# Written-out gathers turned into a loop, with their indices copied to a small tile, in a four-layer graph network

## The diff under test

The 84 gathers of a phase, which were 84 separate pieces of code, become a loop of 7 rounds of 12. The indirect DMA takes its indices from `ixb`, to which `indices` copies six columns before each sixth gather and waits for the copy; the wait on `agg_pe` is now against a value computed from the loop's register, and the other gathers increment `pool_nop`. The lookup's copies count one phase later in `pool_idx`, 2 for 1.

```diff
+            def gather(it, j, phase):
+
+                t = j + GU * it
+                b = j % GB
+                table = (0, 0, 3)[phase]
+                pool.wait_ge(S["agg_pe"], NT * phase + t + 1)
+                if b == 0:
+                    indices(table, it, j, (1, 3, 4)[phase])
+                else:
+                    pool.sem_inc(S["pool_nop"], 1)
+                pool.indirect_dma_start(out=gat[:, b, :], out_offset=None, in_=U[0:NP * (R0, R0, R1)[phase], :],
+                                        in_offset=bass.IndirectOffsetOnAxis(ap=ixb[:, j:j + 1], axis=0)).then_inc(g_in[b], 16)
+
             def gathers(phase):
-
-                table = (0, 0, 3)[phase]
-                for t in range(NT):
-                    pool.wait_ge(S["agg_pe"], NT * phase + t + 1)
-                    pool.indirect_dma_start(out=gat[:, t % GB, :], out_offset=None, in_=U[0:NP * (R0, R0, R1)[phase], :],
-                                            in_offset=bass.IndirectOffsetOnAxis(ap=ix[:, table, t:t + 1], axis=0)).then_inc(g_in[t % GB], 16)
+                with pool.Fori(0, NT // GU) as it:
+                    for j in range(GU):
+                        gather(it, j, phase)
...
             def lookup(it, first):
                 for j in range(2):
-                    indices(1, it, GB * j, 1)
+                    indices(1, it, GB * j, 2)
```

## The computation

```python
def _rgcn_conv(x, src, dst, etype, W, root, b):
    seg = dst * num_rel + etype
    sums = jax.ops.segment_sum(x[src], seg, num_segments=num_nodes * num_rel)
    cnt = jax.ops.segment_sum(ones, seg, num_segments=num_nodes * num_rel)
    mean = (sums / jnp.maximum(cnt, 1.0)[:, None]).reshape(num_nodes, num_rel, -1)
    return jnp.einsum('nri,rio->no', mean, W) + x @ root + b
```

## Baseline

| | |
|---|---|
| median of 3 runs | 2529.6 us (2529.05 to 2537.34) |
| the profiled execution | 2529.05 us, its span 2527.2 us |
| granted TensorE clock, mean | 0.871 of full speed |
| busy: PE, DVE, ACT, POOL | 2107.1, 1233.4, 696.8, 769.2 us |
| gathers of the message phases (L474) | 252, 248.3 us busy, 985 ns each |
| the chain of waits: PE L1480 | 12% of the span |
| the chain of waits: landing of these gathers | 2% of the span |

### One profiled run, no edit

The page is one execution under the profiler, slowest core; times in us unless marked ns, Lnnn a source line. Parts: engine busy times, 40 slices in busy tenths (PEclk is TensorE's granted clock), DMA queues, the critical chain, the costliest instruction groups (busy, mean ns, idle before and its releaser), DMA issues.

```text
span 2527.2 us, 34593 instructions
## 1 busy us (share of the span) xinstructions
PE 2107.1 (83%) x10546; PEld 1787.6 (71%) x10547; DVE 1233.4 (49%) x2010; ACT 696.8 (28%) x899; POOL 769.2 (30%) x689
## 2 busy tenths in 40 slices
PE   3999889989997799689999999859988576487775
PEld 3999875468886685389899999845475465456665
DVE  5741222244433352435555555432244799557995
ACT  1222220022221110035445544430021254113442
POOL 0001765600017626312222222016500164002554
PEclk9999899989998799899999999979988756785555
DMA  3456547824454248547787877658700121001111
GB/s 106 153 181 178 156 132 246 266 81 145 145 153 133 68 153 269 175 151 252 255 263 264 259 252 258 226 174 281 247 32 0 49 72 62 28 7 59 63 57 41
DMA packets 206658, 384.94 MB, mean 152 GB/s; under 512 B 19347, under 2 KB 174373, under 8 KB 206590
## 3 DMA queue, kind: packets, MB, share of 16 engines
q1 hardware_dynamic: 173934, 253.16, 30.6%
q0 software_dynamic: 31216, 128.89, 16.5%
q10 hardware_dynamic: 1440, 1.97, 0.2%
HBM read 295.56 MB, written 88.39 MB: 152 GB/s over the span
## 4 chain that ended last, share of the span: by engine, by line
PE 55%; issue 17%; POOL 9%; DVE 9%; DMA 6%; ACT 2%; another core or an unknown queue 1%; POOLq 0%; SPq 0%; DVEq 0%; ACTq 0%
PE ps L1572 35%; PE ps L1480 12%; POOL arena L557 6%; POOL counts L484 3%; DMA arena<-in_L_gnn_W_rel 2%; DMA arena<-U,ix 2%; PE ps L1585 1%; PE ps L1698 1%; PE ps L1466 1%; PE ps L1464 1%; PE ps L1425 1%; DVE counts L906 1%; DMA x<-in_x 1%; PE ps L1739 1%
## 5 line engine op out<-in xcount | busy, mean ns | idle before, releaser
L1572 PE MATMUL ps<-w_hi,hT_hi 128*128 128x384 f32 x2172 | 773.2, 356 | 62.8 <-DVE hT_lo L1019 22.0
L1572 PE MATMUL ps<-w_hi,hT_lo 128*128 128x384 f32 x2172 | 746.3, 344 | 1.5 <-issue 1.5
L1572 PE MATMUL ps<-w_lo,hT_hi 128*128 128x384 f32 x2172 | 746.0, 343 | 1.9 <-issue 1.9
L1572 PEld LDWEIGHTS ps<-w_hi,hT_hi 128*128 128x128 f32 x2172 | 424.2, 195 | 75.8 <-issue 41.7
L1572 PEld LDWEIGHTS ps<-w_lo,hT_hi 128*128 128x128 f32 x2172 | 423.7, 195 | 4.4 <-issue 4.2
L1572 PEld LDWEIGHTS ps<-w_hi,hT_lo 128*128 128x128 f32 x2172 | 422.2, 194 | 3.0 <-issue 2.9
L1480 PE MATMUL ps<-arena,onehot 128*128 128x512 f32 x1008 | 348.8, 498 | 24.6 <-DMA arena<-U,ix 8.7
L557 POOL TENSOR_TENSOR arena<-arena,counts 128x640 f32<-128x640 f32 x103 | 206.4, 2017 | 470.6 <-DVE arena L1295 470.6
L1480 PEld LDWEIGHTS ps<-arena,onehot 128*128 128x128 f32 x1008 | 184.8, 191 | 189.2 <-issue 180.0
L474 POOL DMA_INDIRECT arena<-U,ix x252 | 248.3, 985 | 215.4 <-PE ps L1480 89.8
L1739 PE MATMUL ps<-R,arena 128*128 (+2 forms) x1000 | 226.6, 410 | 83.7 <-ACT arena L760 83.6
(11 more groups left out here) (227 smaller groups left out, 2088.9 us busy)
## 6 DMA issues: line engine op xcount, KB each, us to landing
arena<-in_L_gnn_W_rel SPq DMA_DIRECT2D x74, 1152.0 KB, 5.6
U<-arena SPq DMA_DIRECT2D x292, 192.0 KB
arena<-in_L_gnn_W SPq DMA_DIRECT2D x36, 1152.0 KB
U<-z SPq DMA_DIRECT2D x28, 864.0 KB
arena<-terms_d SPq DMA_DIRECT2D x42, 320.0 KB, 3.9
arena<-rows_d SPq DMA_DIRECT2D x21, 320.0 KB, 3.7
arena<-in_L_gnn_root SPq DMA_DIRECT2D x4, 1152.0 KB
arena<-U,ix POOLq DMA_INDIRECT x252
```

The costliest lines, as they stand in the source:

```text
L1572: ins = pe.matmul(acc, l, r[:, j, kt, :], start=(n == 0), stop=(n == 3 * KT - 1))
```

## Expected

GpSimd was taken to hold the end of each aggregation phase by up to 0.1 us a tile, TensorE being nearly as slow. Gains of 3 x 4 = 12, less 3 x 1.5 and 0.5, gave about -7 us: 2522.5 us, range 2508 to 2540.

## Timing with the edit

Change in run time: +0.73%.

The kernel with the change takes 2541.36 us (median, 2529.35 to 2559.13), the kernel before, on the same chips, 2526.64 us (2509.22 to 2537.34): a ratio of 1.0073, 95% interval 1.0053 to 1.0092, so 0.7% slower. The profiled execution has a span of 2540.7 us, 13.5 us more than before.

A forecast was written before the change was run, and what follows sets the result against it.

The forecast's parts named there:

- the idle times of 1.8 us behind each seventh or eighth gather: GpSimd in the aggregation phases: gaps of 1.8 to 1.9 us instead of 0.30, read as straight code's instructions arriving late.
- its 7 us a phase: Aggregation phases: some 77 gathers not issued ahead fall from 1.46 to 1.37 us each in the loop; perhaps 4 us left.
- 0.02 to 0.03 us a gather: New gather loops: estimated cost of the wait against a register's value and the increment, giving back 2 us a phase.
- Six gathers with a copy take 8.2 us: The kernel's existing gather loop: 8.19 us for six with their copy, 1.37 each; the new loops were expected to match.
- The prediction's rival: New gather loops: register arithmetic, wait and increment cost 0.15 us a gather, 14 us slower, 2543 us; slower given 0.20.
- a uniform gap of 0.45 us: The rival's sign between gathers on GpSimd: gaps of 0.45 instead of 0.30 us.

## Looking back

### Why the prediction was wrong

**The main cause.** The change made the kernel 0.7% slower, where the prediction had it some 7 us faster. It puts a semaphore increment between the wait for TensorE and the gather, so that the wait is the increment's and the gather only follows it (at each sixth gather it is a copy of indices, with its own wait, that stands between). TensorE's signal then starts a gather 0.8 us later instead of 0.26 us. Added alone to the kernel before, this order made it slower by 1.11% (1.0077 to 1.0144 as a ratio) and the three message phases 17.4 us longer, as much as the whole change did (16.2 us). Taken out of the change in its written-out form, whose phases were 16.9 us longer, they left 8.9 us, which goes to the copies and their waits. With the same 252 increments added to the kernel before but put ahead of the wait, the kernel took 2541.75 us against 2543.04 us, a ratio of 1.0000. GpSimd has little slack in these phases: it needs 1.25 us a gather (1.37 with the copies) where TensorE needs 1.3 us a tile, so what a released gather loses comes out as idle time of TensorE, 38.7 us before the message matmuls instead of 24.6.

The Trainium skill, in "Perfetto Trace Analysis", section "Sequencer-only Instruction (DRAIN, etc)", has such an instruction hold the sequencer through its semaphore wait, and the sequencer turns to the next one only after it; in the section "DMA Instruction — SWDGE (GPSIMD)" a gather is pushed into a wait queue and waits there, already decoded. The traces agree, with 0.54 us between the two orders.

**The long gaps were read wrongly.** The prediction took the idle times of 1.8 us behind each seventh or eighth gather for GpSimd's own, late instructions of written-out code, and expected the loop to remove them; from this came its 7 us a phase. They are waits for TensorE. The change's loop still has 20 of them, and the same code written out has 23. The trace of the kernel before could have told. In its timeline of all engines VectorE, whose one-hot matrices wait for the same semaphore of TensorE, is held and released together with the gather:

```profile
1013.45 0.87 DVE L972 TENSOR_SCALAR onehot<-iota,tab,wgt 128x128 f32<-128x128 f32 x3 [3.21 <-PE ps L1480]
1013.54 0.95 POOL L474 DMA_INDIRECT arena<-U,ix  x1 [1.75 <-PE ps L1480]
```

Two engines that go on 0.09 us apart, both behind a wait for the same tile, have waited for one thing. The gathers behind it ran at full pace because the signals of several tiles had come by then, not because the first had waited for code.

**The wait and the increment were priced by their records.** The prediction gave 0.02 to 0.03 us a gather to the register's wait and the increment, an estimate. The register's wait was indeed free as far as the phases show: with the loop undone they took 385.5 us, with it 384.8. The increment's record is 0.02 us too (17 ns, in the changed kernel), but it delays the gather behind it by 0.54 us when it carries the wait:

```profile
L478 POOLq EVENT_SEMAPHORE  x210: 17/17/17, 371.2 to 1835.3; - x105
```

The cost isn't paid at every gather, either. Where the signal was there before its turn, gathers still follow each other by 1.25 us.

**The copies were priced rightly, but the gain set against them did not come.** Six gathers with a copy take 8.2 us, and each new copy leaves 0.81 us of idle, as in the loop that the kernel already had. The prediction set these 0.7 us against the gaps that it expected to vanish. As the gaps didn't vanish, the copies are a cost: alone, written out and without the other increments, they gave a ratio of 1.0034 (1.0015 to 1.0054) and 8.9 us in the phases. A part of this may be the same delay, as a gather behind a copy started 0.79 us later after a released wait. On top of the increments the copies add little: with them hidden the loop still lost 13.7 of 16.2 us. With twice as many it lost 14.4 us, and there GpSimd's own pace, 84 tiles at 1.50 us or 126 us a phase, accounts for it.

**The prediction's rival came near by luck.** It charged register arithmetic, wait and increment with 0.15 us at every gather and came to 14 us more, 2543 us; measured were 14.7 us more, 2541.36 us. But it expected a uniform gap of 0.45 us, and the gaps are 0.30 us with fewer long ones: the cost sits in the gathers that TensorE's signal releases, 0.54 us each. The range ended at 2540 us, below the price of this rival, which was the strongest that the prediction named.

What stays open: the sum. Some 20 to 30 long idle times lengthened by 0.54 us make 11 to 16 us, which is the size of the loss in the phases of the kernel with increments alone (17.4 us), but letting each gather wait for one tile more, some 1.3 us of TensorE's work, cost the phases only 5.2 us. A model that gives both was not found, and how the change's own 16.2 us divide between increments and copies, which use up the same slack, stays open with it. Nor is it known why the kernel with increments alone lost 1.1% in its median, more than its phases show.

### What to carry to other kernels

Keep a semaphore wait on the instruction that it guards. An instruction of the sequencer put between them (an increment, a placeholder that takes the wait) shows as 0.02 us and here cost 0.54 us each time the signal came late; ahead of the wait the same instruction was free. And before an idle time is put down to code or issue, look whether another engine that waits for the same semaphore is released at the same instant.

### What the hardware did that was not expected

TensorE's signals come late in bursts. In the kernel before the signal of a tile is seen 0.01 us behind the modelled end of its last matmul for most tiles, but every seventh or eighth comes 1 to 2.5 us late, and the next tile's right behind it. VectorE's one-hot matrices, each of which waits for the tile four before, bear it out: they start 0.18 us behind that end for most tiles, but over 1 us behind it for 67 of 240. The gather and the one-hot matrices above (1013.54 and 1013.45) waited for a tile whose matmuls had ended at 1010.97 us by the trace, while TensorE went on with the next tiles without a gap. These are the 1.8 us idle times. They are as frequent with the increment ahead of the wait (84 of 240), which costs nothing, and nearly absent in the kernel with twice the copies (3 late tiles in its first phase, none in the others), where gathers never run more than three at full pace. What holds the signals back was not found.
